# A mixture of eight experts on one core: their loops written out on four engines, and ScalarE's token evictions moved ahead

## The chip, the cores and the metric

One core of a Trainium2 chip runs the whole program. The metric is the device time of one execution in microseconds; the kernel was run three times. A profiled execution of its own gives the trace.

## The reference

The input is 2 x 2048 tokens of 512 numbers. A cross attention with 16 heads over 154 context rows comes first, then a layer norm, and then eight experts, each of which takes the 1024 tokens that score it highest:

```python
scores = softmax(xf @ router_w + router_b)
G, idx = top_k(scores.T, 1024)          # per expert
toks = xf[idx]
h1 = relu(einsum('ekh,ehf->ekf', toks, w1) + b1[:, None, :])   # 512 -> 2048
eo = einsum('ekf,efh->ekh', h1, w2) + b2[:, None, :]           # 2048 -> 512
y = zeros_like(xf).at[idx].add(eo * G[..., None])
```

## The kernel before

The part up to about 566 us (attention, router, choice of tokens) is not touched. What follows is `experts_block`: expert after expert, on five engines with a program each, held together by semaphores. Every fp32 operand is split into a high and a low fp16 half, so one product is three matmuls (high by high, low by high, high by low).

The up projection is done pair by pair: pair j is 256 of the 2048 hidden columns, and a pair's 2 x 2 block product is made of seven block products, numbered 0 to 6 in `product` (six matmuls each), with blocks of tokens in `token_blocks_hi/lo`, and of weights in `up_blocks_hi/lo`. They pass through three banks of `p_products`. ACT copies product 0 out (`product_out`, into `first_product`, semaphore `first_out`), since product 3 writes its bank again. DVE adds the products in seven sums (`product_sum`, 0 to 6), from which the four tiles of `hidden` come; ACT makes relu of each twice (`relu` k = 0 to 3, an fp16 copy and an fp32 one), and DVE subtracts the two (`hidden_low`). All this for one pair is a unit.

An expert is 16 steps on every engine. PE's order within a step is fixed by `MIXED`:

```python
MIXED = (0, "g0", 1, "g1", 2, "g2", 3, "g3", 4, "g4", 5, "g5", 6, "g6", "g7")
```

Numbers are the seven products of the next pair; g0 to g7 are groups of three matmuls of the down projection into `p_results`. Steps 0 to 6 and 15 have a unit, 7 to 14 only groups; step 15's unit is pair 0 of the expert after. So the products of pair j stand in step j - 1. A sum of step s is waited for by products 4, 5 and 6 of that step.

Beside this, expert e prepares expert e + 1. In steps 3, 4 and 5 it turns the eight gathered tiles of 128 tokens: `transposed` on PE (four transposes into the one bank `p_tokens_T`), at g1, g4 and g6 of the step, three, three and two tiles. ACT evicts each (`tokens_out`, semaphore `tok_out`), and PE's next tile waits for that, as there is one bank. After the eighth tile POOL makes three `token_sum`s, and in steps 1 to 5 ACT scans tiles of the next weights for their largest value (`scan_weights`, L128). ACT also rounds weights (`weights_high`), DVE makes the low halves (`weights_low`; an up block of a pair has three parts, a down block one), and POOL adds up weights. `compaction` on PE, in steps 11 and 13, waits for DVE's `one_hot`.

The eight experts are: the first by itself; a loop over the middle ones with the expert's number in a register (`Fori`, PE and DVE experts 1 to 5, ACT and POOL 1 to 6), in which each wait on a computed value is preceded by register instructions; and the last ones again by themselves. SP, which only issues DMAs, has such a loop too. `biased` is DVE's read of the results from `p_results` (in step 15 for the second half), which frees them for the groups g0 to g3 of the next expert's step 0.

## Time and profile before

| | |
|---|---|
| median of 3 runs | 1923.83 us (1923.38 to 1926.04) |
| profiled execution, own time | 1926.33 us |
| its span, first to last instruction | 1924.6 us |
| mean granted clock of TensorE, share of full | 0.948 |
| PE busy | 1712.0 us, 89% |
| DVE busy | 1307.7 us, 68% |
| ACT busy | 1143.7 us, 59% |
| POOL busy | 767.2 us, 40% |

The engines' shares are means over the attention part and the experts. The experts are read apart, by stretches of the timeline and by which engine ended each wait of PE. A busy span of a matmul in the trace is modelled (0.38 us for 512 columns), while the next matmul starts 0.22 us after it; so what PE loses in a wait is the time between the two starts less 0.22.

### The profile page before, as it was taken

The page shows a single profiled execution, that of the slowest core. Times are in us where ns is not written, and L with a number is a line of the kernel's source. Part 1 is how long each engine was busy: PE and PEld are TensorE (multiplying, and loading weights), DVE is VectorE, ACT ScalarE, POOL GpSimd, SP SyncE. Part 2 cuts the span into 40 slices and gives each one's busy share as a digit, 9 for nine tenths or more (in the row PEclk, how much of TensorE's full clock was granted, in tenths as well). Part 3 has the DMA queues.
Part 4 walks back from the last instruction along what each step waited for, and adds up shares of the span by engine and source line. Part 5 has one row for each costly group of instructions (what it writes and reads, how often), then busy time and mean ns, then how long its engine had stood idle before and what let it go on. Part 6 is the DMA issues. An engine that isn't in the chain of part 4 may idle for free.

```text
span 1924.6 us, 29381 instructions
## 1 busy us (share of the span) xinstructions
PE 1712.0 (89%) x9898; PEld 837.1 (43%) x9898; DVE 1307.7 (68%) x2145; ACT 1143.7 (59%) x1736; POOL 767.2 (40%) x675
## 2 busy tenths in 40 slices
PE   7678888888438899999999999999999999999997
PEld 4245444454223444444444444444444444444443
DVE  4687777754568677668667766866777676676650
ACT  2276666666215774775577477567647656764650
POOL 2166666564221433434343343333334443343211
PEclk8779999888659999999999999999999999999999
DMA  4343444243312634554362464445246444515102
GB/s 159 76 101 112 127 124 126 80 153 132 111 45 92 208 121 121 139 154 107 91 191 89 122 164 148 99 99 184 86 115 171 149 110 99 181 51 127 37 10 35
DMA packets 126088, 223.51 MB, mean 116 GB/s; under 512 B 16554, under 2 KB 61994, under 8 KB 125918
## 3 DMA queue, kind: packets, MB, share of 16 engines
q1 hardware_dynamic: 111582, 187.82, 31.2%
q0 software_dynamic: 14336, 33.56, 9.3%
q8 instruction: 90, 1.47, 0.3%
q14 instruction: 80, 0.66, 0.1%
HBM read 174.00 MB, written 33.55 MB: 108 GB/s over the span
## 4 chain that ended last, share of the span: by engine, by line
PE 56%; issue 6%; DVE 5%; POOL 3%; ACT 3%; DMA 0%; POOLq 0%; DVEq 0%; ACTq 0%
PE p_results L2201 9%; PE p_results L2202 9%; PE p_results L2203 9%; PE p_products L2183 8%; PE p_products L2186 8%; PE p_products L2185 8%; PE p_tokens_T L2163 1%; ACT weights_scanned L128 1%; DVE token_blocks_lo L1971 1%; ACT hidden_hi L1629 1%; DVE onehot_p L1902 1%; PE p_tokens_T L2125 1%; DVE first_and_sixth L1950 1%; ACT hidden L1629 0%; ACT tokens_T L1636 0%
## 5 line engine op out<-in xcount | busy, mean ns | idle before, releaser
L2201 PE MATMUL p_results<-down_weights_hi,hidden_hi 128*128 128x512 f16 x1024 | 388.1, 379 | 0.0
L2203 PE MATMUL p_results<-down_weights_hi,hidden_lo 128*128 128x512 f16 x1024 | 388.1, 379 | 0.0
L2202 PE MATMUL p_results<-down_weights_lo,hidden_hi 128*128 128x512 f16 x1024 | 388.1, 379 | 0.0
L1629 ACT ACTIVATE hidden_hi<-hidden,b_scaled,relu_scale 128x512 f16<-128x512 f32 x256 | 206.7, 807 | 272.1 <-DVE hidden L1943 242.2
L2183 PE MATMUL p_products<-token_blocks_hi,up_blocks_hi 128*128 128x512 f16 x896 | 341.2, 381 | 13.0 <-DVE token_blocks_lo L1971 4.4
L2185 PE MATMUL p_products<-token_blocks_lo,up_blocks_hi 128*128 128x512 f16 x896 | 340.9, 380 | 0.0
L2186 PE MATMUL p_products<-token_blocks_hi,up_blocks_lo 128*128 128x512 f16 x896 | 340.9, 380 | 0.0
L1966 DVE TENSOR_TENSOR hidden_lo<-hidden,hidden_hi 128x512 f16<-128x512 f32 x256 | 204.4, 799 | 97.0 <-ACT hidden L1629 96.0
L465 POOL TENSOR_TENSOR probs<-exps,probs 128x512 f16<-128x512 f32 x160 | 188.9, 1185 | 141.0 <-ACT probs L508 139.5
L1629 ACT ACTIVATE hidden<-hidden,b_scaled,relu_scale 128x512 f32<-128x512 f32 x256 | 204.6, 799 | 0.0
L1502 POOL DMA_INDIRECT out_rows<-results,index_scatter x64 | 116.0, 1812 | 217.9 <-ACT results L1660 202.2
L1520 POOL TENSOR_TENSOR up_weight_sums<-weights_raw 128x256 f32<-128x256 f32 x64 | 68.6, 1072 | 289.6 <-DVE up_blocks_lo L1751 198.1
L2203 PEld LDWEIGHTS p_results<-down_weights_hi,hidden_lo 128*128 128x128 f16 x1024 | 100.2, 98 | 120.8
L2201 PEld LDWEIGHTS p_results<-down_weights_hi,hidden_hi 128*128 128x128 f16 x1024 | 100.1, 98 | 116.5
L2202 PEld LDWEIGHTS p_results<-down_weights_lo,hidden_hi 128*128 128x128 f16 x1024 | 100.1, 98 | 116.3
L507 ACT ACTIVATE exps<-p_logits,exp_scale 128x512 f32<-128x512 f32 x160 | 110.2, 689 | 67.4 <-PE p_logits L934 38.0
L2183 PEld LDWEIGHTS p_products<-token_blocks_hi,up_blocks_hi 128*128 128x128 f16 x896 | 87.9, 98 | 121.0 <-DVE token_blocks_lo L1971 5.4
L2186 PEld LDWEIGHTS p_products<-token_blocks_hi,up_blocks_lo 128*128 128x128 f16 x896 | 87.9, 98 | 106.7 <-issue 1.6
L2185 PEld LDWEIGHTS p_products<-token_blocks_lo,up_blocks_hi 128*128 128x128 f16 x896 | 88.0, 98 | 99.2 <-issue 1.1
L1604 ACT ACTIVATE down_weights_hi<-weights_raw,weight_scales 128x1024 f16<-128x1024 f32 x64 | 72.3, 1140 | 96.5 <-PE p_results L2203 52.2
L654 DVE TENSOR_REDUCE max_logit<-p_max 128x2 f32<-128x308 f32 x240 | 107.7, 470 | 31.4 <-PE p_max L989 28.0
L128 ACT ACTIVATE weights_scanned<-weights_scanned 128x1024 f32<-128x1024 f32 x118 | 123.1, 1043 | 3.2 <-DMA weights_scanned<-in_w 2.9
(317 smaller groups left out, 3195.8 us busy)
## 6 DMA issues: line engine op xcount, KB each, us to landing
weights_raw<-in_w SPq DMA_DIRECT2D x128, 512.0 KB, 5.1
weights_scanned<-in_w SPq DMA_DIRECT2D x118, 512.0 KB, 3.9
x_in<-in_x SPq DMA_DIRECT2D x8, 1024.0 KB, 5.4
x_rows<-in_x SPq DMA_DIRECT2D x8, 1024.0 KB, 5.7
q_stack<-q_hi SPq DMA_DIRECT2D x64, 128.0 KB, 3.0
out_rows<-x_rows SPq DMA_DIRECT2D x8, 1024.0 KB, 4.2
normed_rows<-x_normed SPq DMA_DIRECT2D x8, 1024.0 KB, 4.4
q_stack<-q_lo SPq DMA_DIRECT2D x32, 128.0 KB, 2.9
```

The costliest lines, as they stand in the source:

```text
L128: act.activation(tile, tile, ACT.Abs, accum_out=keep["wmax"][:, n // SCANS, n % SCANS:n % SCANS + 1])\
L465: pool.tensor_tensor(pp[:, 1, c % 2, s, :], es[:, n % EXPS, :], pp[:, 0, c % 2, s, :], ALU.subtract).then_inc(p_lo, 1)
L507: act.activation(es[:, n % EXPS, :], pl[:, n % 2, :], ACT.Exp, scale=esc[:, 0:1])
L1502: pool.indirect_dma_start(outr[:, :], bass.IndirectOffsetOnAxis(ap=idx_s[:, tb * TT + t:tb * TT + t + 1], axis=0), yb[:, t, :], None, comp ...
L1629: done = act.activation(rows_of, hid[:, k, :], ACT.Relu, scale=relu_scale[:, bass.ds(e, 1)], bias=b1s[:, bass.ds(e * FC + chunk, 1)])
L1966: dve.tensor_tensor(low, hid[:, k, :], high, ALU.subtract).then_inc(hid_lo, 1)
L2183: pe.matmul(pa[:, bank], w1h[:, j % 2, weights, z, :], xh[:, tokens, z, :], start=begin, stop=False)
L2185: pe.matmul(pa[:, bank], w1h[:, j % 2, weights, z, :], xl[:, tokens, z, :], start=False, stop=False)
L2186: done = pe.matmul(pa[:, bank], w1l[:, j % 2, weights, z, :], xh[:, tokens, z, :], start=False, stop=end)
L2201: pe.matmul(py[:, t, :], high[:, tok], w2h[:, at, :], start=begin, stop=False)
L2202: pe.matmul(py[:, t, :], high[:, tok], w2l[:, at, :], start=False, stop=False)
L2203: done = pe.matmul(py[:, t, :], low[:, tok], w2h[:, at, :], start=False, stop=end)
```

## The change

On POOL, ACT, DVE and PE the loop over the middle experts is gone: the same function is called eight times with plain numbers. SP keeps its loop. Three orders change besides:

- ACT, steps 3 to 5: a `tokens_out` stands ahead of the relu k = 0 and k = 2, and the one that is left after k = 3, where they stood behind k = 0, 1 and 2.
- PE, the very first unit: products 0, 3, 1, 2, 4, 5, 6 in place of 0 to 6; DVE's first sum there waits for four products in place of three.
- DVE, step 15 (pair 0 of the next expert): the two `weights_low` ahead of the first sum move behind the fifth.

```diff
@@ gpsimd
-            expert(0, False)
-            with pool.Fori(1, E - 1) as e:
-                expert(e, False)
-            expert(E - 1, True)
+            for e in range(E):
+                expert(e, e == E - 1)
@@ scalar, expert
                         for k in range(4):
+                            for q in islice(tiles, int(k in (0, 2))):
+                                tokens_out(e + 1, q)
                             for owner, n, part in islice(ups, 1):
                                 weights_high(owner, n, part)
                             relu(*unit, k)
                             for n in islice(scans, 1):
                                 scan_next(e + 1, n)
-                            for q in islice(tiles, 1):
-                                tokens_out(e + 1, q)
+                        for q in tiles:
+                            tokens_out(e + 1, q)
@@ scalar
-            expert(0, False)
-            with act.Fori(1, E - 1) as e:
-                expert(e, False)
-            expert(E - 1, True)
+            for e in range(E):
+                expert(e, e == E - 1)
@@ vector, product_sum
-                    dve.wait_ge(up_done, products + 3)
+                    dve.wait_ge(up_done, products + (4 if is_zero(number) else 3))
@@ vector, unit_work
-                others(2)
+                if j > 0:
+                    others(2)
@@ vector
-            expert(0, False, True)
-            start = order.base - ORDERED
-            with dve.Fori(1, E - 2) as e:
-                order.base = e * ORDERED + start
-                expert(e, False, True)
-            order.base = start + ORDERED * (E - 2)
-            expert(E - 2, False, False)
-            expert(E - 1, True, False)
+            for e in range(E):
+                expert(e, e == E - 1, e < E - 2)
@@ tensor
-            for k in range(len(PRODUCTS)):
+            for k in (0, 3, 1, 2, 4, 5, 6):
                 product(0, 0, k)
-            expert(0, False, True)
-            with pe.Fori(1, E - 2) as e:
-                expert(e, False, True)
-            expert(E - 2, False, False)
-            expert(E - 1, True, False)
+            for e in range(E):
+                expert(e, e == E - 1, e < E - 2)
```

ACT, step 3 of expert 1, before (`tokens_full` is PE's transposes done, L1629 are the relus, L128 the scans, REGISTER_ALU the loop's arithmetic for a wait):

```order
L1617 ACTIVATE first_product<-p_products 128x512 [waits up_products_done]
...
L1611 ACTIVATE up_blocks_hi<-up_weight_sums,weight_scales 128x1024 [waits weight_sums_ready]
...
L1629 ACTIVATE hidden<-hidden,b_scaled,relu_scale 128x512
L128 ACTIVATE weights_scanned,weights_max_parts<-weights_scanned 128x1024 [waits scan_in1]
L1635 ISA
L1636 ACTIVATE tokens_T<-p_tokens_T 128x4x128 [waits tokens_full]
...
L128 ACTIVATE weights_scanned,weights_max_parts<-weights_scanned 128x1024 [waits scan_in0]
L1635 REGISTER_ALU
L1636 ACTIVATE tokens_T<-p_tokens_T 128x4x128 [waits tokens_full]
```

The same place of the change:

```order
L1615 ACTIVATE first_product<-p_products 128x512 [waits up_products_done]
L1634 ACTIVATE tokens_T<-p_tokens_T 128x4x128 [waits tokens_full]
L1609 ACTIVATE up_blocks_hi<-up_weight_sums,weight_scales 128x1024 [waits weight_sums_ready]
...
L128 ACTIVATE weights_scanned,weights_max_parts<-weights_scanned 128x1024 [waits scan_in1]
...
L128 ACTIVATE weights_scanned,weights_max_parts<-weights_scanned 128x1024 [waits scan_in0]
L1634 ACTIVATE tokens_T<-p_tokens_T 128x4x128 [waits tokens_full]
L1627 ACTIVATE hidden_hi<-hidden,b_scaled,relu_scale 128x512 [waits product_sums_done,tanh_done2]
```

The step's first eviction now stands ahead of the first relu; the second keeps its place, after two relus and two scans, but with one eviction less ahead of it within the step.

PE, the very first unit, before: the first matmul of products 0, 1, 2, 3 and 4 (`token_blocks_lo_done` is DVE's low half of a token block, `first_product_out` ACT's copy of product 0):

```order
L2183 MATMUL p_products<-token_blocks_hi,up_blocks_hi 128x512 [waits token_blocks_lo_done,weights_lo_done]
...
L2183 MATMUL p_products<-token_blocks_hi,up_blocks_hi 128x512 [waits token_blocks_lo_done]
...
L2183 MATMUL p_products<-token_blocks_hi,up_blocks_hi 128x512 [waits token_blocks_lo_done]
...
L2183 MATMUL p_products<-token_blocks_hi,up_blocks_hi 128x512 [waits first_product_out,token_blocks_lo_done]
...
L2183 MATMUL p_products<-token_blocks_hi,up_blocks_hi 128x512 [waits product_sums_done,token_blocks_lo_done]
```

The same five places of the change, now products 0, 3, 1, 2 and 4:

```order
L2175 MATMUL p_products<-token_blocks_hi,up_blocks_hi 128x512 [waits token_blocks_lo_done,weights_lo_done]
...
L2175 MATMUL p_products<-token_blocks_hi,up_blocks_hi 128x512 [waits first_product_out,token_blocks_lo_done]
...
L2175 MATMUL p_products<-token_blocks_hi,up_blocks_hi 128x512 [waits token_blocks_lo_done]
...
L2175 MATMUL p_products<-token_blocks_hi,up_blocks_hi 128x512 [waits token_blocks_lo_done]
...
L2175 MATMUL p_products<-token_blocks_hi,up_blocks_hi 128x512 [waits product_sums_done,token_blocks_lo_done]
```

The product that waits for ACT's copy stands second instead of fourth, ahead of two that don't wait for it.

DVE, step 15 of expert 0, before and then in the change:

```order
L1743 SCALAR_TENSOR_TENSOR down_weights_lo<-weights_raw,weight_scales,down_weights_hi 128x1024 x3
L1936 TENSOR_TENSOR first_and_sixth<-p_products,first_product 128x512
...
L1950 TENSOR_TENSOR first_and_sixth<-p_products,first_and_sixth 128x512
L1966 TENSOR_TENSOR hidden_lo<-hidden,hidden_hi 128x512
L1954 TENSOR_TENSOR hidden<-p_products,first_sixth_fifth 128x512
L1983 SCALAR_TENSOR_TENSOR results<-p_results,result_scale,b 128x512
```

```order
L1741 SCALAR_TENSOR_TENSOR down_weights_lo<-weights_raw,weight_scales,down_weights_hi 128x1024
L1934 TENSOR_TENSOR first_and_sixth<-p_products,first_product 128x512
...
L1948 TENSOR_TENSOR first_and_sixth<-p_products,first_and_sixth 128x512
L1741 SCALAR_TENSOR_TENSOR down_weights_lo<-weights_raw,weight_scales,down_weights_hi 128x1024 x2
L1964 TENSOR_TENSOR hidden_lo<-hidden,hidden_hi 128x512
L1952 TENSOR_TENSOR hidden<-p_products,first_sixth_fifth 128x512
L1981 SCALAR_TENSOR_TENSOR results<-p_results,result_scale,b 128x512
```

Two low halves of down weights stand ahead of the last two sums and of the result reads, where they stood ahead of all seven sums.

## Rows read from the trace of the kernel before

**Rows 1.** Busy time by stretch, last expert: length, then each engine.
```profile
1766.00:1912.00 146.00, 145.77 (x676) 65.85 (x674) 73.14 (x111) 65.59 (x93) 32.53 (x28) 1.00 0.16 28
```

**Rows 2.** Waits of PE, 597 to 1911 us: total, times, longest.
```profile
PE p_tokens_T L2163 <- ACT tokens_T L1636: 31.3, 21, 2.0
PE p_products L2183 <- issue: 1.1, 3, 0.4
```

**Rows 3.** Timeline of PE, expert 2, step 4: start, length, what [idle before].
```profile
1006.12 0.38 PE L2203 MATMUL p_results<-down_weights_hi,hidden_lo 128*128 128x512 f16 x1
...
1007.94 0.66 PE L2163 MATMUL p_tokens_T<-identity,gathered 128*128 128x128 f32 x4 [1.44 <-ACT tokens_T L1636]
...
1012.32 0.60 PE L2163 MATMUL p_tokens_T<-identity,gathered 128*128 128x128 f32 x4
```

**Rows 4.** Timeline of ACT in the same step.
```profile
1004.85 0.81 ACT L1629 ACTIVATE hidden_hi<-hidden,b_scaled,relu_scale 128x512 f16<-128x512 f32 x1 [2.27 <-DVE hidden L1943]
...
1006.27 1.04 ACT L128 ACTIVATE weights_scanned<-weights_scanned 128x1024 f32<-128x1024 f32 x1
...
1007.31 0.57 ACT L1636 ACTIVATE tokens_T<-p_tokens_T 128x512 f32<-128x512 f32 x1
1007.79 0.80 ACT L1629 ACTIVATE hidden_hi<-hidden,b_scaled,relu_scale 128x512 f16<-128x512 f32 x1
...
1009.20 1.04 ACT L128 ACTIVATE weights_scanned<-weights_scanned 128x1024 f32<-128x1024 f32 x1
...
1010.24 0.58 ACT L1636 ACTIVATE tokens_T<-p_tokens_T 128x512 f32<-128x512 f32 x1
```

**Rows 5.** Timeline of ACT, POOL, DVE and PE, expert 2, steps 5 and 6.
```profile
1027.45 0.58 ACT L1636 ACTIVATE tokens_T<-p_tokens_T 128x512 f32<-128x512 f32 x1
...
1028.10 2.54 POOL L1533 TENSOR_TENSOR gathered<-tokens_T 128x1024 f32<-128x1024 f32 x1 [15.90 <-ACT tokens_T L1636]
...
1033.37 2.80 POOL L1538 TENSOR_TENSOR tokens_T<-tokens_T 128x1024 f32<-128x1024 f32 x1
...
1033.88 3.37 DVE L1743 SCALAR_TENSOR_TENSOR down_weights_lo<-weights_raw,weight_scales,down_weights_hi 128x1024 f16<-128x1024 f32 x1
1037.18 0.68 DVE L1936 TENSOR_TENSOR first_and_sixth<-p_products,first_product 128x512 f32<-128x512 f32 x1
...
1037.94 0.38 PE L2183 MATMUL p_products<-token_blocks_hi,up_blocks_hi 128*128 128x512 f16 x1
```

**Rows 6.** Timeline of PE, ACT and DVE around the first unit.
```profile
578.63 0.38 PE L2186 MATMUL p_products<-token_blocks_hi,up_blocks_lo 128*128 128x512 f16 x1
583.40 0.61 PE L2183 MATMUL p_products<-token_blocks_hi,up_blocks_hi 128*128 128x512 f16 x1 [4.39 <-DVE token_blocks_lo L1971]
...
588.50 0.45 PE L2183 MATMUL p_products<-token_blocks_hi,up_blocks_hi 128*128 128x512 f16 x1
...
590.96 0.38 PE L2183 MATMUL p_products<-token_blocks_hi,up_blocks_hi 128*128 128x512 f16 x1 [0.93 <-DVE first_and_sixth L1936]
...
587.65 0.58 ACT L1617 ACTIVATE first_product<-p_products 128x512 f32<-128x512 f32 x1
...
590.13 0.68 DVE L1936 TENSOR_TENSOR first_and_sixth<-p_products,first_product 128x512 f32<-128x512 f32 x1
```

**Rows 7.** Timeline of PE, expert 1, step 11.
```profile
904.57 0.38 PE L2203 MATMUL p_results<-down_weights_hi,hidden_lo 128*128 128x512 f16 x1
905.07 0.57 PE L2147 MATMUL p_tokens_T<-carried,onehot_p 128*128 128x40 bf16 x16
```

**Rows 8.** Timeline of PE, expert 0, step 3.
```profile
658.20 0.63 PE L2163 MATMUL p_tokens_T<-identity,gathered 128*128 128x128 f32 x4 [2.00 <-ACT tokens_T L1636]
```

**Rows 9.** Timeline of DVE and PE, expert 6, last step, and expert 7.
```profile
1752.41 1.28 DVE L1743 SCALAR_TENSOR_TENSOR down_weights_lo<-weights_raw,weight_scales,down_weights_hi 128x1024 f16<-128x1024 f32 x1 [3.90 <-ACT down_weights_hi L1604]
...
1765.48 2.06 DVE L1983 SCALAR_TENSOR_TENSOR results<-p_results,result_scale,b 128x512 f32<-128x512 f32 x3
...
1768.51 0.38 PE L2201 MATMUL p_results<-down_weights_hi,hidden_hi 128*128 128x512 f16 x1
```

More of the change, by code:

```diff
@@ L1984, in biased @@
                                          ALU.mult, ALU.add).then_inc(y_free, 1)
-            ORDERED = 1 + 3 + 3 + 10
             dve.wait_ge(parts_ready, 1)
```

## The prediction

> **What bounds the kernel now.** I read the stretches first, then the waits of PE by their releaser, and then the timelines of PE and of the engine it waits for, at each place where the diff moves something. In the last expert, where no tokens are turned, PE is busy for 145.77 of 146.00 us at full clock [rows 1]: the experts are bound by PE, and only PE's named waits can be won back. The list of PE's waits names the second tile's, on ACT's eviction: 31.3 us in 21 waits, which is one in each of steps 3, 4 and 5 of the seven experts that prepare another. Three short waits are marked as issue, 1.1 us [rows 2]. A wait costs the distance of the two starts less the 0.22 us that a matmul takes anyway: in expert 2, step 4, it is 1007.94 - 1006.12 - 0.22 = 1.60 us, where the row says 1.44 [rows 3]. So 0.16 is added for each wait: 31.3 + 21 x 0.16 = 34.7 us lost in the second tiles' waits.
>
> **ACT's evictions, the gain.** In that step ACT stood idle for 2.27 us ahead of relu 0, which waited for DVE [rows 4]. An eviction takes 0.57 and now fits into that idle time, well ahead of PE's second tile. The 21 waits should go. Expert 0's is 2.16 in step 3 (2.00 + 0.16) [rows 8], and I take 1.60 for its other two: 5.4. That leaves 34.7 - 5.4 = 29.3 us for experts 1 to 6.
>
> **The third tile.** It needs the second eviction, which still stands behind two relus and two scans. Relu 1 moves up to 1007.31, since no eviction lies ahead of it any more; then 1007.79 to 1010.24, less 0.48, puts the eviction at 1009.76 and its end, with 0.06 until PE starts (1007.31 + 0.57 to 1007.94), at 1010.40 [rows 3, 4]. PE, 1.60 earlier, comes to it at 1012.32 - 1.60 = 1010.72. The margin is 0.32 us: no new wait, but little to spare. In expert 0 the chain was later by 2.16 - 1.60 = 0.56 in step 3, and ACT has one more half of weights among the relus there, which I price as the scan, 1.04 [rows 4, 8]. So its third tile waits for 0.56 + 1.04 - 0.32 = 1.28 us in step 3, and for some 0.8 in step 4, where I take the chain as hardly late: 2.1 us back.
>
> **The new wait, in step 6.** Product 4 of step 6 waits for sum 0 of DVE. Before, this had no slack at all: sum 0 from 1037.18, 0.68 long, product 4 at 1037.94, with no idle shown. Sum 0 stands behind three down low halves, which took 3.37 us beside POOL's last token sum, and starts 1.01 us after that sum's end (1033.37 + 2.80 = 1036.17). POOL's chain starts at 1028.10, right after the eighth eviction (1027.45 + 0.58) [rows 5]. What releases it moves up by the one eviction of 0.48 that no longer stands ahead of it in step 5, beside what all engines gain in steps 3 and 4; PE gains step 5's 1.60 as well. The difference, 1.60 - 0.48 = 1.12 us, is a new wait, in each expert that prepares another. In experts 1 to 6 it takes back 6 x 1.12 = 6.7 of 29.3: 22.6 stays. For expert 0: 5.4 - 2.1 - 1.1 = 2.2. The bounds of this wait are nothing, if DVE's low halves run faster when they meet POOL's sum elsewhere, and the whole 1.60, if the chain doesn't move: over seven experts 7.8 us better, or 3.4 worse.
>
> The rows show DVE's low halves slowed beside POOL's sum, and not whether they stop entirely: 1.01 us lie between the sum's end and sum 0, less than the 1.28 of one low half alone [rows 5, 9]. The Trainium skill (SBUF — State Buffer, Who interferes with whom) has DVE and GpSimd take their shared port pair as an exclusive lock, and the loser block fully. By it a low half of 1.28 would stand whole behind the sum, the wait would be some 0.3 longer, and the seven experts 2 us worse; the row, being shorter, speaks against that here.
>
> **The loops.** At the back edges three issue waits vanish: 1.1 + 3 x 0.16 = 1.6 us [rows 2]. In step 11 of expert 1 the compaction starts 0.50 after the matmul before it, 0.28 late; in expert 0, written out, this isn't there. I put it down to DVE's loop arithmetic and take it as gone in experts 1 to 5: 1.4 us [rows 7]. The bounds are 0 and this.
>
> **The first unit, a loss.** Product 0's last matmul starts at 578.63. Before, PE then waited for DVE's low half of a block, until 583.40. Now product 3 comes next, which needs ACT's copy of product 0. ACT's order is unchanged there, so the copy ends at 587.65 + 0.58 = 588.23 and PE starts at 588.3. Products 1 and 2 took 5.1 us from 583.40 to 588.50, 0.43 per matmul, twice the usual distance, that is at the lower clock level [rows 6]. After a longer idle time I take the same: two products until 593.4, the third's six matmuls at 0.22 until 594.7, and 0.25 more until its result is there. DVE's first sum, which now needs four products, starts at 594.95 instead of 590.13, and product 4, 0.83 after it, at 595.8 instead of 590.96: 4.8 us lost. What follows in expert 0 waits for these sums, so nothing gives it back. Bounds: all eighteen matmuls at the lower level, 1.3 more; all at the higher, 2.5 less; and no loss at all, which I take as a rival.
>
> **DVE, step 15.** Two low halves of at most 1.28 now lie ahead of the result reads. Of the reads that start at 1765.48, the first ends a third of 2.06 later, at 1766.17; with 2.56 more and 0.06 until PE, 1768.79, against the group that needs it at 1768.51 [rows 9]. Late by 0 to 0.28, seven times: at most 2.0 us. I take nothing, since part of the shift falls into DVE's waits between sums.
>
> **The sum.** 22.6 + 2.2 + 1.6 + 1.4 - 4.8 = 23.0 us of gain. The profiled execution's own time is 1926.33, so it would be 1903.3; the median of the runs is 2.5 below it, so I forecast 1901.
>
> **The rivals.**
> - *The third tile's wait takes the second's place.* With a margin of 0.32, a slightly later relu 0 (relative to PE, which now runs ahead) or slower scans suffice. Steps 3 and 4 have a third tile. For it: the margin, and expert 0, where by the same rows it happens. Against it: relu 0 hangs on DVE and so on PE's own products, and moves with them. At 0.7 us in each of 12 such places it takes 8.4 us: 1909.5.
> - *No new wait in step 6.* Then 6 x 1.12 and expert 0's come on top, 7.8 us: 1893. Against it: the rows show no slack to begin with [rows 5].
> - *The first unit costs nothing,* because copy or sum come out earlier, or what follows had slack: 4.8 us better, 1896. Against it: ACT's copy is not moved by the change [rows 6].
> - *The change does not do what it says:* ACT's idle time ahead of relu 0 lies elsewhere in most steps, or the eviction delays relu 0 and all behind it, so that the second tile is as late as before. Then the new orders give nothing, the first unit's loss and the loops' gain nearly cancel (4.8 - 3.0): 1925.6. The idle of 2.27 against 0.57 speaks against it [rows 4].
> - *Slower: the code must be fetched.* Five or six copies of an expert's instructions take the place of one; if PE had to wait for them, it would lose more than the 23 us from 3.8 us per expert on, over six experts, and with twice that the time is 1924 - 23 + 46 = 1947. Against it: the last expert is written out already, on every engine, and PE is busy for 145.77 of 146.00 there [rows 1].
>
> Of the last one the Trainium skill (Runtime: NRT & Kernel Launch, Instruction fetch mechanics) says that straight code is streamed in blocks of 256 instructions with a mostly hidden cost, while a taken branch to a target outside the window stops for a fetch. The three issue waits at the loop's back edges agree [rows 2]; by that rule the rival falls away.
>
> **How the numbers follow.** My forecast gets 0.50, the third tile's wait 0.18, no wait in step 6 0.11, the first unit for nothing 0.09, no effect 0.03, slower 0.04, and 0.05 is for faster in ways not listed. The likeliest case's own range comes from its bounds, mostly the step 6 wait (+3.4), step 15 (+2.0), the first unit (+1.3, -2.5) and the steadier part of them together: 1897 to 1905. To leave out no more than 2 in 10 the range reaches to the third tile's wait above and nearly to the missing wait of step 6 below: 1894 to 1910. A difference under 0.2%, 3.8 us, can't be told from none in this kernel's measurements. Faster: 0.93, same: 0.03, slower: 0.04.
>
> **What the changed profile would show.** The eviction's waits at the second tile gone in experts 1 to 6, no waits at the third, and in expert 0 two of 1.3 and 0.8 at the third tile. A wait of about 1.1 us for DVE's first sum at product 4 of step 6, seven times. At the first unit PE idle for more than 9 us ahead of product 3, and product 4 at 595.8. No issue waits, and compaction 0.22 behind the matmul before it. An expert's period shorter by 1.60 x 3 - 1.12 + 0.28, near 4 us. What would prove me wrong is a wait at g6 in every expert, a product 4 in step 6 that waits for nothing, or gaps of PE that no semaphore ends, spread over experts 1 to 5.

## The result, and the profile after

| | before | changed |
|---|---|---|
| median of 4 runs each, same chip | 1923.61 us (1923.11 to 1926.04) | 1898.16 us (1896.57 to 1900.70) |
| mean granted clock of TensorE | 0.948 | 0.949 |

The ratio is 0.9866 with a 95% interval of 0.9849 to 0.9884: 25.5 us faster. The forecast was 1901, range 1894 to 1910.

The part before the experts is the same program and still differs from one execution to the next: the last matmul of the very first product starts at 578.63 before and at 575.81 in the changed kernel's trace. I therefore compare traces from that matmul on. To the last matmul it is 1332.8 us before and 1307.4 now, 25.3 less, which agrees with the medians. In the same way three stretches can be told apart: from that matmul to product 4 (the first unit), from there to the second matmul of group g5 in step 6 of expert 0, which lies behind that step's wait for the first sum, and from there to the last matmul (the rest). Below, "all" is their sum.

| from the first product's last matmul, us | first unit | expert 0, to g5 of step 6 | the rest | all | against before |
|---|---|---|---|---|---|
| before | 12.33 | 118.75 | 1201.68 | 1332.76 | |
| changed | 16.57 | 116.86 | 1174.01 | 1307.44 | -25.3 |
| evictions only | 12.06 | 116.90 | 1177.07 | 1306.03 | -26.7 |
| written out only | 12.03 | 118.76 | 1199.20 | 1329.99 | -2.8 |
| first unit only | 16.47 | 118.76 | 1201.61 | 1336.84 | +4.1 |
| first unit undone | 12.23 | 116.89 | 1174.00 | 1303.12 | -29.6 |
| second eviction earlier | 16.49 | 118.02 | 1172.31 | 1306.82 | -25.9 |
| second eviction later | 16.57 | 126.60 | 1214.56 | 1357.73 | +25.0 |
| low halves undone | 16.44 | 116.93 | 1173.99 | 1307.36 | -25.4 |
| copy earlier | 12.12 | 118.60 | 1173.99 | 1304.71 | -28.1 |
| token sums later | 16.40 | 114.88 | 1207.44 | 1338.72 | +6.0 |
| first sum ahead | 16.46 | 114.89 | 1168.31 | 1299.66 | -33.1 |
| three combined | 11.85 | 114.39 | 1210.27 | 1336.51 | +3.8 |
| two combined | 12.52 | 114.87 | 1168.31 | 1295.70 | -37.1 |

The lower rows are the experiments below, from one profiled execution each. Where a row and its median part by a few us, the part before the experts differs.

Of the waits of PE in the changed kernel, from 580 us on (waited for: us in total, times, longest), these answer to [rows 2]:

```profile
PE p_products L2175 <- ACT first_product L1615: 12.5, 4, 9.8
PE p_products L2175 <- DVE first_and_sixth L1934: 7.4, 8, 1.8
PE p_tokens_T L2155 <- ACT tokens_T L1634: 2.1, 2, 1.2
```

The 31.3 us on ACT's eviction have become 2.1 in two waits, both expert 0's. The issue waits are gone. New is the longest wait for ACT's copy, in the first unit. Of the eight waits for DVE's first sum one is the first unit's (0.94, where it was 0.93), and seven are the step 6s: new in experts 1 to 6, while in expert 0 an idle time of 0.61 us before has become 1.82. [rows 5] are of expert 2, which had none. The place of [rows 3], in PE's timeline (start, length, what):

```profile
999.14 0.38 PE L2195 MATMUL p_results<-down_weights_hi,hidden_lo 128*128 128x512 f16 x1
999.36 0.60 PE L2155 MATMUL p_tokens_T<-identity,gathered 128*128 128x128 f32 x4
...
1003.68 0.60 PE L2155 MATMUL p_tokens_T<-identity,gathered 128*128 128x128 f32 x4
```

The second tile follows 0.22 us behind the matmul before it, and the third comes 4.32 later, without idle time. The same step on ACT, for [rows 4]:

```profile
993.73 0.60 ACT L1634 ACTIVATE tokens_T<-p_tokens_T 128x512 f32<-128x512 f32 x1
997.85 0.81 ACT L1627 ACTIVATE hidden_hi<-hidden,b_scaled,relu_scale 128x512 f16<-128x512 f32 x1 [2.21 <-DVE hidden L1941]
...
1002.76 0.58 ACT L1634 ACTIVATE tokens_T<-p_tokens_T 128x512 f32<-128x512 f32 x1
```

The first eviction is at 993.73, in time that was idle. The second ends at 1003.34, 0.34 us before PE comes to the third tile. The prediction's margin of 0.32 had 0.06 taken off until PE starts; so reckoned, 0.28 was there. Steps 5 and 6, ACT, POOL, DVE and PE, for [rows 5]:

```profile
1018.32 0.57 ACT L1634 ACTIVATE tokens_T<-p_tokens_T 128x512 f32<-128x512 f32 x1
...
1018.97 2.37 POOL L1533 TENSOR_TENSOR gathered<-tokens_T 128x1024 f32<-128x1024 f32 x1 [13.47 <-ACT tokens_T L1634]
...
1024.06 2.79 POOL L1538 TENSOR_TENSOR tokens_T<-tokens_T 128x1024 f32<-128x1024 f32 x1
1024.57 3.36 DVE L1741 SCALAR_TENSOR_TENSOR down_weights_lo<-weights_raw,weight_scales,down_weights_hi 128x1024 f16<-128x1024 f32 x1
1027.86 0.68 DVE L1934 TENSOR_TENSOR first_and_sixth<-p_products,first_product 128x512 f32<-128x512 f32 x1
...
1028.59 0.39 PE L2175 MATMUL p_products<-token_blocks_hi,up_blocks_hi 128*128 128x512 f16 x1 [0.78 <-DVE first_and_sixth L1934]
```

The wait that was forecast is there: one down low half (DVE's instruction that makes the low half of a block of down weights) lasts 3.36 us beside POOL's last token sum, the first sum follows, and PE's product 4 has stood idle for 0.78, which with 0.16 makes 0.94. The first unit, for [rows 6], on ACT and PE:

```profile
585.22 0.58 ACT L1615 ACTIVATE first_product<-p_products 128x512 f32<-128x512 f32 x1
585.94 0.59 PE L2175 MATMUL p_products<-token_blocks_hi,up_blocks_hi 128*128 128x512 f16 x1 [9.75 <-ACT first_product L1615]
...
588.46 0.61 PE L2175 MATMUL p_products<-token_blocks_hi,up_blocks_hi 128*128 128x512 f16 x1
588.89 0.40 PE L2177 MATMUL p_products<-token_blocks_lo,up_blocks_hi 128*128 128x512 f16 x1
...
592.38 0.38 PE L2175 MATMUL p_products<-token_blocks_hi,up_blocks_hi 128*128 128x512 f16 x1 [0.94 <-DVE first_and_sixth L1934]
```

PE stands idle for 9.75 us. Then the matmuls come 0.43 apart, the lower level of the clock, but only up to the eighth, at 588.89; from there on they are 0.22 apart. In [rows 7]' place the compaction now follows 0.22 behind its predecessor:

```profile
900.11 0.38 PE L2195 MATMUL p_results<-down_weights_hi,hidden_lo 128*128 128x512 f16 x1
900.33 0.56 PE L2139 MATMUL p_tokens_T<-carried,onehot_p 128*128 128x40 bf16 x16
```

In [rows 9]' place (the first of DVE's three reads, and the group of expert 7's step 0 that needs it) PE doesn't wait: the read ends at 1740.25, 0.12 us before the group. It comes 2.17 us later than before, measured from that group (1768.51 - 1765.48 less 1740.37 - 1739.51). [rows 1]' place is the same 146 us of the last expert, PE's busy time first:

```profile
1739.51 0.74 DVE L1981 SCALAR_TENSOR_TENSOR results<-p_results,result_scale,b 128x512 f32<-128x512 f32 x1
1740.37 0.38 PE L2193 MATMUL p_results<-down_weights_hi,hidden_hi 128*128 128x512 f16 x1
```
```profile
1738.00:1884.00 146.00, 145.63 (x675) 65.81 (x673) 76.35 (x114) 67.53 (x97) 32.44 (x28) 1.00 0.16 31
```

### The profile page after: what moved, and what is told of

Its sections match the earlier page's. It is cut to its first block, busy times and chain, and to the rows that moved or that the text cites. A ratio compares the mean times of both kernels' runs of the same rounds, so it can differ in the third digit from the quotient of the medians.

```text
span 1896.7 us, 27384 instructions
## 1 busy us (share of the span) xinstructions
PE 1701.0 (90%) x9898; PEld 834.7 (44%) x9898; DVE 1310.0 (69%) x2145; ACT 1143.5 (60%) x1736; POOL 758.0 (40%) x675
## 4 chain that ended last, share of the span: by engine, by line
PE 59%; ACT 6%; DVE 6%; issue 2%; POOL 0%; DMA 0%; POOLq 0%; ACTq 0%; DVEq 0%
PE p_results L2193 11%; PE p_results L2195 11%; PE p_results L2194 11%; PE p_products L2175 8%; PE p_products L2178 8%; PE p_products L2177 8%; ACT hidden_hi L1627 2%; ACT weights_scanned L128 1%; ACT hidden L1627 1%; PE p_tokens_T L2155 1%; DVE hidden_lo L1964 1%; DVE down_weights_lo L1741 1%; PE p_tokens_T L2117 1%; DVE hidden L1941 0%; DVE first_and_sixth L1934 0%
## 5 line engine op out<-in xcount | busy, mean ns | idle before, releaser
L2175 PE MATMUL p_products<-token_blocks_hi,up_blocks_hi 128*128 128x512 f16 x896 | 340.7, 380 | 23.2 <-ACT first_product L1615 12.5
L1520 POOL TENSOR_TENSOR up_weight_sums<-weights_raw 128x256 f32<-128x256 f32 x64 | 62.7, 979 | 288.2 <-DVE up_blocks_lo L1749 197.0
L128 ACT ACTIVATE weights_scanned<-weights_scanned 128x1024 f32<-128x1024 f32 x118 | 123.1, 1043 | 2.6 <-DMA weights_scanned<-in_w 2.2
```

The source lines that it names most:

```text
L128: act.activation(tile, tile, ACT.Abs, accum_out=keep["wmax"][:, n // SCANS, n % SCANS:n % SCANS + 1])\
L2175: pe.matmul(pa[:, bank], w1h[:, j % 2, weights, z, :], xh[:, tokens, z, :], start=begin, stop=False)
```

## The experiments

Each is compared with the kernel before on the same chip.

**Evictions only.** The kernel before with its loops:

```diff
                         for k in range(4):
+                            for q in islice(tiles, int(k in (0, 2))):
+                                tokens_out(e + 1, q)
                             ...
-                            for q in islice(tiles, 1):
-                                tokens_out(e + 1, q)
+                        for q in tiles:
+                            tokens_out(e + 1, q)
```

> The kernel before with its loops, and only ScalarE's evictions in their new places. My theory: the second tiles' waits go (three of 1.65 us in an expert) and a wait of 0.9 us for the first sum comes in step 6, so 4.0 us are won in each of experts 1 to 6 and 1.9 in expert 0: 26 us, 1897.6. The rival, that written-out code is needed for it since ScalarE's register instructions ahead of each wait use up the small margin of the third tile: third tiles wait for 0.3 us or more in steps 3 and 4 of the looped experts, and the time is 1901 or above. The rival that the gain of the change comes from the written-out loops: no more than 5 us won here, 1919 or above.

Measured: 1895.77 us against 1922.78, ratio 0.9860 (0.9846 to 0.9875). In the trace the second tiles' waits are gone, step 6 has its wait for the first sum, 0.95 to 1.02 in experts 1 to 6 and 1.99 in expert 0, and no third tile waits but expert 0's two. The evictions alone gain more than the whole change, and they don't need the written-out code: both rivals fall.

**Written out only.** The changed kernel with its three orders as before.

```diff
-                            for q in islice(tiles, int(k in (0, 2))):
-                                tokens_out(e + 1, q)
...
-            for k in (0, 3, 1, 2, 4, 5, 6):
+            for k in range(len(PRODUCTS)):
                 product(0, 0, k)
```

> The eight experts written out, with all three orders as before. My theory: the issue waits at the back edges (1.75 us in all) and the 0.28 us ahead of each compaction of step 11 in experts 1 to 5 (1.4) go, nothing else: 3.2 us won, 1920.4. The rival, that written-out code must be fetched: gaps of TensorE that no semaphore ends, and 1923.6 or slower. The rival that register instructions cost more than these gaps: 5 us or more won, 1918 or less.

Measured: 1919.89 us against 1922.78, ratio 0.9988 (0.9980 to 0.9997), 2.9 us; the trace says 2.8, of which 0.3 is the first unit, whose stretch varies by as much from one execution to the next. No gap without a releaser appears. The second tiles' waits are longer by 0.08 each in experts 1 to 5 and shorter by as much in expert 6 (32.2 us in all where they were 31.3), which gives a part of it back:

```profile
PE p_tokens_T L2152 <- ACT tokens_T L1634: 32.2, 21, 2.0
```

**First unit only.** The kernel before with two lines changed:

```diff
-                    dve.wait_ge(up_done, products + 3)
+                    dve.wait_ge(up_done, products + (4 if is_zero(number) else 3))
...
-            for k in range(len(PRODUCTS)):
+            for k in (0, 3, 1, 2, 4, 5, 6):
```

> The kernel before, with only the order of the very first unit changed (product 3 second, the first sum waits for four products). My theory: TensorE waits for ScalarE's copy, idle for 9.8 us, and product 4 and all after it come 4.2 us later: 1927.8. The rival, that the experts' chain has slack there: unchanged at 1923.6. If the chip's clock stays at its lower level for all 18 matmuls, 5.5 us or more.

Measured: 1928.48 us against 1922.78, ratio 1.0034 (1.0021 to 1.0047), that is 4.0 to 9.0 us slower. The trace has 16.47 - 12.33 = 4.1, at the edge of that interval. The loss is real and isn't given back.

**First unit undone.** The changed kernel with the same two lines as before.

```diff
-                    dve.wait_ge(up_done, products + (4 if is_zero(number) else 3))
+                    dve.wait_ge(up_done, products + 3)
...
-            for k in (0, 3, 1, 2, 4, 5, 6):
+            for k in range(len(PRODUCTS)):
```

> The changed kernel with the first unit's order as before. My theory: 4.2 us better than the changed kernel, 1894.0. The rival, that the later waits of expert 0 swallow it: its waits for the first and fifth sums and for ScalarE's copy grow by as much, and the time stays at 1898.

Measured: 1893.24 us against 1922.78, ratio 0.9849 (0.9836 to 0.9861). The trace gains 4.3 us on the changed kernel, all of it ahead of product 4; the waits that follow are unchanged.

**Copy earlier.** The changed kernel; ACT copies the first product before it makes the summed token blocks:

```diff
+            product_out(0, 0)
             for b in range(2, BLOCKS7):
                 tokens_high(0, b)
             weights_high(0, 2, 2)
-            product_out(0, 0)
```

> The changed kernel, with ScalarE's copy of the very first product ahead of its token halves 2 to 6. My theory: the loss of the first unit is the place of this copy. Product 3 is then done within TensorE's idle time, products 1 and 2 come when VectorE's low halves are there, and product 4 about 12.2 us after product 0 instead of 16.6: 4.2 us better, 1894.0, and not more, since the first sum stands behind VectorE's own low halves. The rival that it gains beyond the old order: 1892 or less. The rival that product 3 waits for something else, as its tokens: no gain.

Measured: 1895.60 us against 1924.50, ratio 0.9851 (0.9835 to 0.9868). Product 4 comes 12.12 us after product 0, as I expected, but the trace gains only 2.7 in all, since the stretch after it is 118.60 instead of 116.86. PE's timeline shows why:

```profile
588.42 0.59 PE L2175 MATMUL p_products<-token_blocks_hi,up_blocks_hi 128*128 128x512 f16 x1 [4.80 <-DVE first_and_sixth L1934]
588.80 0.63 PE L2177 MATMUL p_products<-token_blocks_lo,up_blocks_hi 128*128 128x512 f16 x1
```

Products 3, 1 and 2 are done early, one idle time of 4.80 us stands right ahead of product 4, and from there the matmuls come 0.43 apart, until 593.07. In the old order the slow matmuls are products 1 and 2, which DVE's low halves and its late first sum hide. Here they are products 4 and 5, and nothing hides them: eleven at 0.21 more are 2.3 us, of which shorter waits behind them give back 0.6.

**Low halves undone.** The changed kernel, DVE's step 15 as before:

```diff
-                if j > 0:
-                    others(2)
+                others(2)
                 product_sum(e, j, 0)
```

> The changed kernel, with VectorE's two down low halves of step 15 ahead of the first sum again. My theory: nothing of this lies on TensorE's path in either place, 1898.2, within 1 us. The rival, that the halves behind the fifth sum set back the result reads: TensorE's groups in step 0 wait, and undoing it wins up to 2 us.

Measured: 1897.42 us against 1924.50, ratio 0.9861 (0.9845 to 0.9878). The trace differs by 0.1 us. This edit costs and brings nothing.

**Second eviction earlier.** The changed kernel:

```diff
-                            for q in islice(tiles, int(k in (0, 2))):
+                            for q in islice(tiles, int(k in (0, 1))):
```

> The changed kernel, with ScalarE's second eviction of a step ahead of relu k = 1 in place of k = 2. My theory of step 6: the wait for the first sum comes from VectorE's down low half, which lasts 3.36 us since it stands beside GpSimd's last token sum. The eighth eviction comes 2.45 us earlier (relu 1.41 and scan 1.04), GpSimd's last sum then ends at about the time at which the low half starts, the half takes 1.3 us, and the seven waits of step 6 vanish (6.8 us); so do expert 0's two waits of the third tile (2.0 us). 1889.4. The rival, that the low half is slow for another reason: step 6's waits stay, and only expert 0's 2 us are won, 1896. The rival that a relu set back by 0.48 us costs as much per expert elsewhere: 1898 or slower.

Measured: 1897.64 us against 1924.50, ratio 0.9856 (0.9840 to 0.9873); 0.6 us in the trace, where I expected 8.8. DVE, POOL, ACT and PE in expert 2:

```profile
1018.96 2.74 POOL L1533 TENSOR_TENSOR gathered<-tokens_T 128x1024 f32<-128x1024 f32 x1 [11.03 <-ACT tokens_T L1634]
...
1019.41 2.85 DVE L1964 TENSOR_TENSOR hidden_lo<-hidden,hidden_hi 128x512 f16<-128x512 f32 x1
...
1022.78 2.24 DVE L1964 TENSOR_TENSOR hidden_lo<-hidden,hidden_hi 128x512 f16<-128x512 f32 x1
...
1028.32 1.27 DVE L1741 SCALAR_TENSOR_TENSOR down_weights_lo<-weights_raw,weight_scales,down_weights_hi 128x1024 f16<-128x1024 f32 x1
...
1022.95 0.81 ACT L1627 ACTIVATE hidden_hi<-hidden,b_scaled,relu_scale 128x512 f16<-128x512 f32 x1 [1.62 <-DVE hidden L1952]
...
1028.18 0.57 ACT L1615 ACTIVATE first_product<-p_products 128x512 f32<-128x512 f32 x1
```
```profile
PE p_products L2175 <- ACT first_product L1615: 6.7, 10, 1.4
```

The down low half takes 1.27 us once POOL is done, so my reason for step 6's wait held, and the waits for the first sum are gone. But the token sums have only moved onto the low halves of `hidden` in step 5, which take 2.85 and 2.24 us in place of 0.68. The sum behind them is late, relu k = 2 waits for it (1.62 idle), ACT's whole queue moves back, and PE's product 3 in step 6 waits for ACT's copy, 0.66 us. In expert 0 PE waits for such a low half itself, 1.5 us.

**Second eviction later.** The changed kernel:

```diff
-                            for q in islice(tiles, int(k in (0, 2))):
+                            for q in islice(tiles, int(k in (0, 3))):
```

> The changed kernel, with the second eviction of a step ahead of relu k = 3 in place of k = 2, that is 2.45 us later. My theory: the third tile has a margin of 0.32 us, so in steps 3 and 4 it now waits for 2.1 us in the looped experts, and step 6's wait for the first sum grows from 0.94 by 2.45 to 3.4: 6.7 us in each of experts 1 to 6 and 7.4 in expert 0, 47.6 us, 1945.8. If the margin was larger than I worked out, the third tile's wait is smaller by as much. The rival that GpSimd's chain doesn't set step 6's wait: it stays at 0.9, and the time is about 1929.

Measured: 1946.61 us against 1924.50, ratio 1.0110 (1.0090 to 1.0129). Third tiles wait for 2.3 to 2.7 us in experts 1 to 6. The total agrees with the expectation, its parts don't: step 6's wait is 0.7 to 1.5 there, not 3.4, and the time is lost elsewhere. PE behind the third tile's wait, in step 3 of expert 2 and then of expert 1:

```profile
1008.57 1.08 PE L2155 MATMUL p_tokens_T<-identity,gathered 128*128 128x128 f32 x4 [2.30 <-ACT tokens_T L1634]
1009.45 0.63 PE L2193 MATMUL p_results<-down_weights_hi,hidden_hi 128*128 128x512 f16 x1
1009.87 0.63 PE L2194 MATMUL p_results<-down_weights_lo,hidden_hi 128*128 128x512 f16 x1
...
841.74 0.63 PE L2155 MATMUL p_tokens_T<-identity,gathered 128*128 128x128 f32 x4 [2.41 <-ACT tokens_T L1634]
842.21 0.38 PE L2193 MATMUL p_results<-down_weights_hi,hidden_hi 128*128 128x512 f16 x1
842.42 0.38 PE L2194 MATMUL p_results<-down_weights_lo,hidden_hi 128*128 128x512 f16 x1
```

Behind the idle time of 2.30 us the matmuls are 0.43 apart for a while (granted clock 0.53 from 1008.60 to 1012.00), behind the longer one of 2.41 us they are 0.22 apart (granted clock 1.00 from 841.80 to 845.20). Experts 1 to 6 have twelve such waits, with idle times of 2.13 to 2.52 us: behind seven the lower level follows, at once or up to 1.3 us later, and costs about 1.7 us; behind five, of 2.13, 2.18, 2.22, 2.25 and 2.41 us, it doesn't. The twelve waits are 29.2 us, the slower matmuls 11.7, and step 6 gives back 0.7: together 40.2 of the 40.6 us by which the rest is longer than the changed kernel's. Step 6 is less late than reckoned since here the low half waits for the second token sum only (it lasts 3.37 and ends 1.09 us after it), and the third token sum comes behind the low half: it takes 3.34.

```profile
1049.97 2.67 POOL L1536 TENSOR_TENSOR gathered<-tokens_T,gathered 128x1024 f32<-128x1024 f32 x1
1052.61 3.34 POOL L1538 TENSOR_TENSOR tokens_T<-tokens_T 128x1024 f32<-128x1024 f32 x1
1050.36 3.37 DVE L1741 SCALAR_TENSOR_TENSOR down_weights_lo<-weights_raw,weight_scales,down_weights_hi 128x1024 f16<-128x1024 f32 x1
...
1054.97 0.14 DVE L1757 COPY weights_max<-b_max 128x1 f32<-128x1 f32 x1
```

The copy of one number for each partition, beside that token sum, takes its usual 0.14.

**Token sums later.** The changed kernel:

```diff
                 if k == 0:
                     pool.wait_ge(tok_out, (e + 1) * TILES)
+                    pool.wait_ge(sums_done, pair_number(e - 1, PAIRS - 1) * SUMS_OF_PAIR + 7)
```

> The changed kernel, with GpSimd's first token sum waiting for the last product sum of step 6, so that the three token sums (7.9 us) lie beside step 7 and 8, where VectorE has no product sums. My theory, after the run with the earlier eviction: VectorE's work of two operands in the buffers stands still while a token sum runs, wherever that is. Here the low half before the first sum of step 6 takes 1.3 us, none of step 5's low halves is stretched, and the seven waits of step 6 go: 6.8 us, 1891.4. The rival, that a new wait takes their place as it did there (for ScalarE's copy, 0.66 per expert): 1896. The rival that the later token sums set back the next expert's weight sums and tokens and TensorE waits in steps 8 to 15: slower than 1898.

Measured: 1928.97 us against 1923.11, ratio 1.0031 (1.0021 to 1.0042): 31 us slower than the changed kernel in the trace. Step 6's waits are gone, as expected. In their place PE waits in step 7 for `powers`, the scales of the next expert's weights, which DVE works out by tiny instructions. DVE and POOL, and then PE:

```profile
1043.72 2.68 POOL L1537 TENSOR_TENSOR gathered<-tokens_T,gathered 128x1024 f32<-128x1024 f32 x1
1046.36 2.33 POOL L1539 TENSOR_TENSOR tokens_T<-tokens_T 128x1024 f32<-128x1024 f32 x1
1044.68 1.73 DVE L1765 SCALAR_TENSOR_TENSOR max_all<-max_all 1x1 f32<-1x1 f32 x1
1046.44 2.27 DVE L1767 TENSOR_SCALAR max_all<-max_all 1x3 f32<-1x3 f32 x1
```
```profile
1049.65 0.59 PE L2111 MATMUL p_tokens_T<-powers,ones_row 1*128 1x6 f32 x2 [3.29 <-DVE powers L1772]
1050.17 0.61 PE L2194 MATMUL p_results<-down_weights_hi,hidden_hi 128*128 128x512 f16 x1
1050.57 0.63 PE L2195 MATMUL p_results<-down_weights_lo,hidden_hi 128*128 128x512 f16 x1
```
```profile
1050.00:1056.00 6.00, 6.00 (x16) 2.23 (x16) 5.73 (x11) 5.58 (x8) 3.10 (x4) 0.50 0.01 3
```

An instruction on a single number lasts 1.73 us, one on three numbers 2.27, each until a token sum ends; in the kernel before they take 0.15 and 0.16. The first reads two operands from SBUF, the second, a `TENSOR_SCALAR`, only one. PE idles for 3.29 us, and then the clock is at its lower level (0.50 of full in the last row, third figure from the end) for some 14 matmuls, another 2.9 us. All seven waits are this long, and what follows them isn't the same: the lower level costs 1.3 to 2.9 us, 13.2 in all. This is the rival on GpSimd's chain, though the wait is another than it named, in step 7 and for `powers`, not in steps 8 to 15.

**First sum ahead.** The changed kernel; in step 6 (pair 7) DVE's down low half goes behind the fifth sum:

```diff
-                if j > 0:
+                if 0 < j < PAIRS - 1:
                     others(2)
```

> The changed kernel, with VectorE's down low half of step 6 behind the fifth sum instead of ahead of the first. GpSimd's token sums stay beside step 6. My theory: the sums read one operand from the banks and are not stopped by GpSimd, so the first sum comes as soon as product 2 is there, and the seven waits go: 6.8 us, 1891.4. The rival, that a product sum is stopped beside a token sum just as a low half is: the wait stays at 0.9 us or so, 1898.

Measured: 1888.74 us against 1923.11, ratio 0.9819 (0.9805 to 0.9832). The trace gains 7.8 us on the changed kernel, and all seven waits are gone. POOL and DVE in expert 2:

```profile
1020.80 2.80 POOL L1538 TENSOR_TENSOR tokens_T<-tokens_T 128x1024 f32<-128x1024 f32 x1
1019.52 1.86 DVE L1964 TENSOR_TENSOR hidden_lo<-hidden,hidden_hi 128x512 f16<-128x512 f32 x1 [0.90 <-ACT hidden L1627]
1022.10 0.69 DVE L1934 TENSOR_TENSOR first_and_sixth<-p_products,first_product 128x512 f32<-128x512 f32 x1 [0.72 <-PE p_products L2178]
...
1027.19 1.28 DVE L1741 SCALAR_TENSOR_TENSOR down_weights_lo<-weights_raw,weight_scales,down_weights_hi 128x1024 f16<-128x1024 f32 x1
```

The first two sums run beside the last token sum, at 0.69 us each, not held up at all, while the low half of `hidden` ahead of them is (1.86). The down low half now comes at 1027.19, after POOL's sum, and takes 1.28.

**Three combined.** The changed kernel, with first unit undone, token sums later, and the second eviction earlier.

```diff
-                            for q in islice(tiles, int(k in (0, 2))):
+                            for q in islice(tiles, int(k in (0, 1))):
...
+                    pool.wait_ge(sums_done, pair_number(e - 1, PAIRS - 1) * SUMS_OF_PAIR + 7)
...
-            for k in (0, 3, 1, 2, 4, 5, 6):
+            for k in range(len(PRODUCTS)):
```

> The changed kernel with three edits: the first unit's order as before (-5 us as measured), the token sums later (-6.8), the second eviction ahead of relu k = 1 (-2.0, the two third-tile waits of expert 0). 1884.4 if they add up. If the earlier eviction still costs what it did when it met the token sums: no waits of product 3 for the copy should be seen here, since the token sums don't follow it. The rival: it costs 0.7 per expert in any case, 1889.

Measured: 1924.36 us against 1923.11, ratio 1.0008 (0.9999 to 1.0017). It has the later token sums' wait for `powers` in every expert. The forecast of 1884.4 counted on 6.8 us from the later token sums, and that step failed as in the run before. As expected, with the token sums away experts 1 to 6 show no wait for ACT's copy. The rest is 2.8 us longer than with the later token sums alone, and that is the clock: behind the same seven waits of 3.28 us the lower level costs 16.0 us in this execution, where it cost 13.2. So the earlier eviction cost nothing by itself.

**Two combined.** The changed kernel with the two edits that paid.

```diff
-                if j > 0:
+                if 0 < j < PAIRS - 1:
...
-                    dve.wait_ge(up_done, products + (4 if is_zero(number) else 3))
+                    dve.wait_ge(up_done, products + 3)
...
-            for k in (0, 3, 1, 2, 4, 5, 6):
+            for k in range(len(PRODUCTS)):
```

> The changed kernel with the two edits that paid by themselves: the first unit's order as before, and the down low half of step 6 behind the fifth sum. The first was worth 4.3 us by the trace, the second 7.7. If they add up: 12.0 us below the changed kernel, 1886. The rival, that expert 0 keeps one of them back since both lie ahead of its later waits: 1888 or more.

Measured: 1887.39 us against 1924.42, ratio 0.9802 (0.9789 to 0.9816). The trace is 11.7 us below the changed kernel's, the sum of 4.3 and 7.8 within half a microsecond. It is the fastest version here: 37.0 us below the kernel before. After 660 us all that is left of PE's waits is expert 0's two third tiles:

```profile
PE p_tokens_T L2155 <- ACT tokens_T L1634: 2.1, 2, 1.2
```

## Why the prediction was right, and where it was not

- **The bound and the gain.** PE's waits on the eviction were the time to win. The run with the evictions alone gains 26.7 us in the trace, where the whole change gains 25.3. Forecast for experts 1 to 6 without the loops: 22.6; in that run's trace, 1201.68 - 1177.07 = 24.6. The 18 waits had cost 29.2 us, as reckoned (29.3).
- **The third tile.** The margin held (0.28 for 0.32), so the rival with the largest chance didn't come about. Expert 0's two waits were put at 1.28 and 0.8, and are 1.33 and 1.11. Its wait in step 6 grew by 1.21, from 0.77 to 1.98, for 1.1. Expert 0 gained 1.9 for 2.2.
- **The new wait of step 6.** Forecast 1.12, measured 0.94 in experts 1 to 6. POOL's three sums took 7.88 us (1018.97 to 1026.85) where they had taken 8.07 before; that is the difference. My working of this step had a flaw: it spoke of three down low halves that took 3.37 us. The row shows one. It is one instruction that stands still until the token sum ends, and so the next sentence, by which the row speaks against a full stop, was wrong too. The low half ends 1.08 us after the token sum and takes 1.27 to 1.28 alone; the 0.2 between them may be what the rough spans of POOL leave open. The tiny instructions in "token sums later" show the full stop more closely: they end within 0.02 us of the token sums. The Trainium skill (SBUF — State Buffer, Who interferes with whom) says just that: an exclusive lock, which also stops a VectorE instruction with two SBUF inputs while GpSimd reads SBUF, but not one with at most one SBUF input, as long as that one isn't in a mode that uses both ports. The product sums, with one input from PSUM, ran at 0.69 us beside a token sum, which agrees; and that whoever is first makes the other wait agrees with the token sum of 3.34 behind a low half. The `TENSOR_SCALAR` on three numbers has one SBUF input and still stood for 2.27 us, and the copy of one number didn't (0.14); no run here shows in which modes they ran.
- **The loops.** Forecast 3.0, measured 2.9 in the runs, and 1177.07 - 1174.01 = 3.1 between the traces with the evictions moved. Both reasons show in the traces: 1.7 us at the four back edges (three issue waits, and 0.16 at 1268.41) and 1.4 ahead of the compactions. With the evictions in their old places the waits that are left grew by 0.9, which I hadn't seen. Nothing was lost to fetching code. By the Trainium skill (Runtime: NRT & Kernel Launch, Instruction fetch mechanics) straight code streams in mostly hidden; the trace agrees, with no gap over 0.1 us but the six named waits in experts 1 to 6 of the changed kernel.
- **The first unit.** Forecast -4.8, measured -4.2. The first unit lasts 11.9 to 12.5 us in six traces of the old order and 16.4 to 16.6 in seven of the new. The wait was 0.5 longer than reckoned (10.13 us between the last matmul of product 0 and the first of product 3, for 9.67), and the 18 matmuls with their end shorter by 1.1 (6.44 for 7.5): the clock rose after seven of them (after 7 to 10 in the other traces of this order), and I had carried the lower level over all twelve of [rows 6]. This is the term that was mis-sized.
- **DVE's step 15.** Nothing, as taken: 0.1 us when undone, and the read was still 0.12 us ahead of the group.

Together: 23.0 forecast, 25.3 in the trace. Of the difference 1.1 lies in step 6's wait (six times 0.18) and 0.6 in the first unit; expert 0 took 0.3 away. Most of the 0.9 that is left is a cost of the second tiles' waits that I hadn't reckoned: behind each of the 15 in the looped experts the second transpose of the tile started 0.165 us after the first, and without the wait it starts 0.109 after it, 15 x 0.056 = 0.8. The chances were on the side that came; the rival that ended slower, code fetching, left no trace at all.

## What to carry to other kernels

An eviction that a busy engine's next tile waits for belongs into its own engine's idle time, ahead of work that must wait for something else. But then follow what it releases: here POOL's sums start when the last eviction ends, and the VectorE instructions with two operands in SBUF that meet them stand still until they end, even one on a single number. Moving the meeting place only moved the wait, twice; what paid was to reorder VectorE, so that those of its instructions that read PSUM, and that TensorE waits for, meet them. And moving a product ahead gains nothing when the one input that it waits for still comes late: here it cost 4.2 us.

## What the runs showed of the hardware

- **The clock after a wait.** In the experts, behind idle times of up to 2.0 us, matmuls stayed 0.22 apart. Behind 2.1 to 2.5 us (second eviction later) they did so in five waits of twelve, and in the other seven came at the lower level for some time, which cost about 1.7 us on top of the wait. Behind 3.3 us (token sums later, three combined) the lower level followed each time, for 7 to 15 matmuls and 1.3 to 3.0 us, and behind 4.80 us (copy earlier) for eleven and a part of a twelfth, 2.3 us. So two waits of one length don't cost the same. What one costs depends on this, and on whether the slow matmuls lie beside other work, as in the old order of the first unit.
- **A tiny instruction is not a cheap one.** 0.15 us became 1.73, and 0.16 became 2.27, beside a GpSimd sum of 128 x 1024.
